# A third PSUM bank for the early maxima passes of two cross attentions

## What was changed

The early passes go round banks 3, 7 and 6. The semaphore `mx_free` starts at 3 in place of 2, and the passes of the attention phase, which took one credit off their count, no longer do; they go round three banks as before. VectorE zeroes bank 6 after the key phase: this was so in the first attention, and is new in the second, where the bank was zeroed only ahead of the self attention (L1867). VectorE waits for its own reduces ahead of either zeroing.

```diff
-        EARLY_BANKS = (3, 7)
+        EARLY_BANKS = (3, 7, 6)
         MAX_BANKS = (4, 5, 3)
...
         def max_bank(cx, count):
 
             if count < cx.early_total:
-                return bank(EARLY_BANKS[count % 2])
+                return bank(EARLY_BANKS[count % 3])
             return bank(MAX_BANKS[(count - cx.early_total) % 3])
...
                     k0, m = cx.spans[c]
-                    late = self.count >= cx.early_total
-                    nc.tensor.wait_ge(mx_free, self.w.up(mx_free) - (1 if late else 0))
+                    nc.tensor.wait_ge(mx_free, self.w.up(mx_free))
...
             keys_dve(w, x0, first, second, side)
+            nc.vector.wait_ge(mx_free, w.same(mx_free))
             link(w, nc.vector.memset(bank(6), 0.0))
             att_dve(w, x0, x0_finish, mx, lambda: x0_decay(w))
...
             keys_dve(w, x2, first, side=lambda j: mx.reduces(early[j]))
             nc.vector.sem_inc(x2_built, 1)
+            nc.vector.wait_ge(mx_free, w.same(mx_free))
+            link(w, nc.vector.memset(bank(6), 0.0))
             att_dve(w, x2, x2_finish, mx)
...
-                pool.sem_inc(mx_free, 2)
+                pool.sem_inc(mx_free, 3)
...
-                w.skip(mx_free, 2)
+                w.skip(mx_free, 3)
```

## What the kernel has to compute

```python
def _attend(q, k, v, k_mask=None):            # layer 0, 16 heads of 16
    scores = jnp.einsum('bqnd,bknd->bnqk', q, k) * scale
    ...
    probs = jax.nn.softmax(scores, axis=-1)
    return jnp.einsum('bnqk,bknd->bqnd', probs, v)
...
txt_x = _attend(q, k, v, k_mask)              # 1,344 context rows
img_x = _attend(q, k_img, v_img)              # the first 257 context rows
out = (txt_x + img_x).reshape(b, -1, n * d)
...
a_k = split_heads(adapter @ Wk, adapter_len)  # layer 2, 32 heads of 8
a_v = split_heads(adapter @ Wv, adapter_len)
a_scores = jnp.einsum('bhqd,bhkd->bhqk', q, a_k) * inv_sqrt_d
a_scores = jnp.tanh(gate) * jax.nn.softmax(a_scores.astype(jnp.float32), axis=-1)
attn_output = attn_output + jnp.einsum('bhqk,bhkd->bqhd', a_scores, a_v)
```

## Baseline

| what | before |
|---|---|
| time, median of 2 runs | 674.34 us (666.91 and 681.76) |
| the profiled execution | 666.91 us; span of its slowest core 665.1 us |
| TensorE matmul busy | 560.4 us (84%) |
| VectorE / ScalarE / GpSimd busy | 370.8 / 335.5 / 66.0 us |
| chain that ended last, by engine | PE 62%, DVE 18%, ACT 13% |
| 48 to 96 us (first attention, mostly keys) | PE busy 37.50, DVE 39.09, ACT 31.87 us; clock 0.86 |
| 460 to 513 us (second attention, mostly keys) | PE busy 43.80, DVE 43.26, ACT 30.12 us; clock 0.94 |
| TensorE's waits for a maxima bank, 40 to 84 us | 8.4 us, 6 times |
| the same, 448 to 502 us | 6.7 us, 6 times |

### One profiled run, no edit

The page is one execution under the profiler, slowest core; times in us unless marked ns, Lnnn a source line. Parts: engine busy times, 40 slices in busy tenths (PEclk is TensorE's granted clock), DMA queues, the critical chain, the costliest instruction groups (busy, mean ns, idle before and its releaser), DMA issues.

```text
span 665.1 us, 11064 instructions; the slowest of 8 cores (658.1 to 665.1 us)
## 1 busy us (share of the span) xinstructions
PE 560.4 (84%) x4295; PEld 365.8 (55%) x4296; DVE 370.8 (56%) x1026; ACT 335.5 (50%) x672; POOL 66.0 (10%) x106
## 2 busy tenths in 40 slices
PE   3598789999846789889999997879879999875798
PEld 1344434444335556646888885655434655564697
DVE  2658787874746732154333337766789896024512
ACT  1478637678813742154111124787545777943331
POOL 3122200000000000039000001202210000000031
PEclk9789869999967779989999999799998999969699
DMA  7940000000040000020545551000017000093000
GB/s 160 296 132 1 1 0 1 2 1 1 1 170 26 1 32 1 5 114 25 157 153 155 159 162 40 1 1 1 1 25 260 2 2 1 4 316 146 0 1 9
DMA packets 15956, 42.71 MB, mean 64 GB/s; under 512 B 2704, under 2 KB 4368, under 8 KB 15392
## 3 DMA queue, kind: packets, MB, share of 16 engines
q1 hardware_dynamic: 15904, 42.01, 20.2%
HBM read 41.87 MB, written 0.13 MB: 63 GB/s over the span
## 4 chain that ended last, share of the span: by engine, by line
PE 62%; DVE 18%; ACT 13%; issue 3%; DMA 2%; POOL 1%; SPq 0%; DVEq 0%; ACTq 0%; POOLq 0%
PE PS L623 7%; PE PS L655 7%; PE PS L639 5%; PE PS L495 4%; PE PS L1460 4%; PE PS L1449 4%; PE PS L1452 4%; ACT arena L718 4%; DVE arena L742 4%; PE PS L1490 3%; PE PS L342 3%; PE PS L1511 3%; PE PS L1494 2%; PE PS L1938 2%; DMA arena<-in_w_x 2%
## 5 line engine op out<-in xcount | busy, mean ns | idle before, releaser
L742 DVE TENSOR_REDUCE arena<-PS 128x1 f32<-128x401 f32 (+2 forms) x256 | 135.6, 570 | 16.7 <-PE PS L623 12.9
L718 ACT ACTIVATE arena<-PS 128x512 f32<-128x512 f32 (+2 forms) x216 | 117.1, 594 | 37.9 <-PE PS L639 35.9
L623 PE MATMUL PS<-arena 128*128 128x401 bf16 (+2 forms) x256 | 87.5, 359 | 19.3 <-DVE arena L742 17.0
L639 PE MATMUL PS<-arena 128*128 128x256 bf16 (+1 forms) x432 | 72.8, 278 | 0.2 <-ACT arena L718 0.2
L655 PE MATMUL PS<-arena 128*9 128x128 f32 (+4 forms) x1280 | 67.5, 313 | 1.5 <-ACT arena L718 0.9
L523 ACT ACTIVATE arena<-PS 128x1024 bf16<-128x1024 bf16 (+4 forms) x51 | 45.2, 888 | 39.9 <-PE PS L511 22.5
L623 PEld LDWEIGHTS PS<-arena 128*128 128x128 bf16 x256 | 24.8, 100 | 60.4 <-DVE arena L742 48.2
L639 PEld LDWEIGHTS PS<-arena 128*128 128x128 bf16 (+1 forms) x432 | 39.7, 100 | 22.9 <-issue 12.1
L1719 DVE TENSOR_TENSOR arena<-arena,PS 128x256 f32<-128x256 f32 x33 | 13.9, 422 | 64.1 <-PE PS L1455 57.0
L1563 ACT ACTIVATE arena<-PS 128x256 f32<-128x256 f32 x33 | 12.6, 384 | 72.2 <-PE PS L1449 72.2
L511 PEld LDWEIGHTS PS<-identb,arena 128*128 128x128 bf16 (+3 forms) x496 | 30.3, 101 | 21.3 <-issue 15.5
(11 more groups left out here) (314 smaller groups left out, 908.2 us busy)
## 6 DMA issues: line engine op xcount, KB each, us to landing
ring<-in_chunks_f SPq DMA_DIRECT2D x38, 416.0 KB, 3.3
arena<-in_chunks_f SPq DMA_DIRECT2D x20, 416.0 KB, 11.6
arena<-in_chunks_f SPq DMA_DIRECT2D x13, 288.0 KB, 7.8
arena<-in_mlp_f SPq DMA_DIRECT2D x1, 2048.0 KB, 8.9
ctxT<-in_ctxT SPq DMA_DIRECT2D x1, 1344.0 KB, 16.4
arena<-in_w_x SPq DMA_DIRECT2D x2, 512.0 KB, 10.8
qkvo_w<-in_w_f SPq DMA_DIRECT2D x1, 1024.0 KB, 13.4
arena<-in_down_f SPq DMA_DIRECT2D x1, 1024.0 KB, 10.9
```

The costliest lines, as they stand in the source:

```text
L623: nc.tensor.matmul(max_bank(cx, self.count)[:, 0:m], cx.QT[:, head, i * P:(i + 1) * P], cx.kT[:, head * 16 // cx.H, k0:k0 + m], start=True ...
L639: ins = nc.tensor.matmul(bank((2 * e + half) % 3)[:n, s % 2 * 256:s % 2 * 256 + 256], cx.kT[:, g * 4 + s, k0:k0 + n], cx.QTm[g % 2][:, s * ...
L718: nc.scalar.activation(cx.p[e % 2][:n, half * 512:half * 512 + 512], bank((2 * e + half) % 3)[:n, :], ACT.Exp).then_inc(p_ready, 1)
L742: nc.vector.tensor_reduce(cx.mpart[:, i, h, c:c + 1], max_bank(cx, self.count)[:, 0:m], AX.X, ALU.max).then_inc(mx_free, 1)
```

## On the chip

Slower: a run takes 1.4% more time than it did.

| | before | after |
|---|---|---|
| time, median | 681.59 us of 12 executions (665.78 to 693.96) | 675.87 us of 14 (674.08 to 677.04) |
| ratio of the compared executions | | 1.0145, 95% interval 1.0115 to 1.0174 |
| cores of the profiled execution | 658.1 to 665.1 us | 654.6 to 656.6 us (six cores), 672.0 us (two) |

By the ratio the kernel became 1.45% slower; by the two medians it became 0.8% faster (675.87 / 681.59 = 0.9916). The two differ because the ratio leaves out executions in which one die runs behind the other at a lower granted clock: that left the kernel before with its two executions near 666 us (its ten others took 679 to 694 us), and the changed kernel with five in which a pair of cores on each die ran behind.

A forecast was written before the change was run, and what follows sets the result against it. The chain of waits was taken to run through the second attention's key loop, where TensorE waits for a bank. Second attention -4.3 us and first -1.6 us gave -5.9, from 666.9 to 661.0 us; 661.5 us was taken, range 657.5 to 668 us.

The forecast's parts named there:

- from 666.9 us of the profiled execution: Whole kernel: the starting time from which the forecast takes 5.9 us, giving 661.0 us.
- way to a slower kernel: Both attentions: denser TensorE granted less clock (0.86 for 0.94, 0.78 for 0.86), adding 4.1 and 3.8 us, ending at 669 us.
- Second attention's loop: Second attention's key phase: third bank cuts the period from 4.40 to close to 3.3 us; four tiles save 4.4 us.
- Tail of that phase and its zeroing: Second attention: two later three-pass tiles give back VectorE's 0.39 us wait for transposes; new zeroing on VectorE costs 0.5 us.
- First attention: First attention's key phase: last tiles' 1.15 us transpose wait and about 0.5 us at first two three-pass tiles, saving 1.6 us.

## Afterwards

### Why the prediction was wrong

The forecast was 661.5 us, in 657.5 to 668; the measurement gave 675.87 us and a ratio of 1.0145.

**The step that failed: "from 666.9 us of the profiled execution".** It took for granted that the changed kernel would be measured at the granted clock of that profile. In all 14 executions of the changed kernel two to six cores had a mean clock of 0.88 to 0.89 in place of 0.91 to 0.93 and spanned 671 to 675 us, while the other cores spanned 654 to 658 us. In the traced one the two cores were granted 0.81 from 446.9 to 609 us. From the first copy of keys in the second attention to that attention's last addition they took 146.9 us where the other cores took 129.7: 17.2 us more, and this low clock is the main cause of the measured outcome. That is why the ratio came out at 1.0145: it sets the changed kernel beside two executions of the kernel before of 665.78 and 666.91 us, the second of which was traced and has no core below 0.918. The ten others of the kernel before took 679 to 694 us. With the same changed kernel measured again beside the kernel before, no core of either had the low clock, and it took 659.7 against 665.8 us, a ratio of 0.9907 (0.9890 to 0.9924).

**The clock as a cause of slowness was named, but as a price of the change.** The prediction's way to a slower kernel had 0.86 in place of 0.94 in the second attention, because TensorE is denser, and 669 us. A lower clock did decide the outcome, but the runs don't show it as the change's doing: in the trace it began 16 us ahead of that attention's first early pass; the kernel before had cores with low mean clocks too (cores 6 and 7 at 0.895 in an execution of 683.57 us); and with every key projection of the second attention made twice, four of seven executions had none of it. Why all 14 executions of the first measurement had it, and none of four in the second, stays open. In the first, 10 of 12 of the kernel before were long too (679 us or more), so 14 of 14 doesn't set the changed kernel apart; that the change makes the low clock somewhat more frequent is not excluded.

**Second attention's loop: right, a little small.** Forecast: period from 4.40 to 3.3 us, 4.4 us saved. Measured without the low clock: 3.12 us, 1.28 us less for each of four tiles, and 31.3 us from first to last key copy in place of 36.4, 5.1 us saved. TensorE's own work had been put at 3.30 us and VectorE's at 3.19, by taking each one's idle time from the period; with three passes in one piece, and their three reduces in 1.53 in place of 1.58 us, neither engine has idle time in 3.12 us.

**Tail of that phase and its zeroing: right, the zeroing a little small.** 0.4 us back and 0.5 us for the zeroing were forecast, 0.1 us in all. From the last key copy to the attention's last addition it went from 98.1 to 98.4 us; with the wait put back but the zeroing kept, from 98.1 to 98.9. So the zeroing costs about 0.8 us and the third bank gives 0.5 back.

**First attention: too small.** 1.6 us were forecast. With the third bank there alone the ratio was 0.9941, so 3.9 us. The zeroing that ends the key phase starts 1.6 us earlier with that change alone (medians of the cores, 81.05 and 79.45 us) and 1.0 us earlier with the whole change (80.05); that is near the forecast's size, though single cores of the kernel before differ by more (79.8 to 83.6 us). The rest was missed: from the zeroing to the attention's last addition it takes 102.3 to 102.6 us on all cores of the remeasured changed kernel, in place of 104.1 to 104.3 on six of eight before. It goes with TensorE being at half clock for less of the time behind the zeroing. The 12 us after the zeroing, on the slowest core before, on core 7 before, which took 102.7 us, and on the slowest core of the remeasured changed kernel (last figures: granted clock, DMA share, GB/s):

```profile
83.60:95.60 12.00, 9.90 (x35) 3.91 (x35) 10.84 (x25) 3.50 (x6) 0.00 (x0) 0.58 0.00 1
```

```profile
81.20:93.20 12.00, 9.63 (x46) 3.60 (x46) 11.12 (x27) 4.17 (x7) 0.00 (x0) 0.72 0.00 1
```

```profile
80.60:92.60 12.00, 10.08 (x45) 3.59 (x46) 11.36 (x26) 4.37 (x7) 0.00 (x0) 0.71 0.01 2
```

The clock is 0.71 in place of 0.58, and 45 matmuls are done in place of 35; core 7 shows that two banks can come to the same. What sets where the clock rises there stays open.

**A loss that was not forecast.** What follows the second attention grew from 80.0 to 81.6 us on seven cores of eight, with the third bank in the second attention alone too, and not with it in the first alone (80.1). Its instructions are the same. One core of the remeasured changed kernel took 78.9 us for it, and with the keys made from zeros four cores took 79.9 to 80.0 us and four 81.5 to 81.6. The second 20 us behind that attention's last addition, before and after:

```profile
605.00:625.00 20.00, 9.27 (x39) 6.34 (x38) 8.34 (x25) 7.57 (x15) 0.00 (x0) 0.74 0.01 2
```

```profile
595.50:615.50 20.00, 9.63 (x34) 6.45 (x34) 8.32 (x24) 6.01 (x12) 0.00 (x0) 0.68 0.11 42
```

The clock is 0.68 in place of 0.74 while TensorE is busy for half of the time: the clock falls at other points of the same work. The DMA engines are busier in this stretch (0.11 against 0.01), but that is not the loss: with the third bank in the first attention alone their share is 0.15 on core 0 in its second 20 us, and what follows takes 80.1 us there.

Medians over the cores sum to -1.0 (up to the first zeroing) - 1.7 (from there to the first attention's last addition) - 5.1 + 0.3 + 1.6 = -5.9 us, beside the 6.2 us of the ratio 0.9907. So the 5.9 us that the prediction took off in all came out in the sum, and in part by luck: the second attention's loop gave 0.7 us more than its 4.4 and the first attention 1.1 us more than its 1.6, and a loss of 1.6 us was missing.

### What to carry to other kernels

A ratio says what a change did only if both sides ran at the same granted clock: read the clock of each core, and compare cores without a low stretch with such cores, before a cause is looked for in the kernel. A third buffer pays where the row of the bound engine shows a wait that the buffer ends and the chain runs through it; its gain is the difference of the loop's period. Terms of 1 to 2 us come and go with the places where TensorE falls to half clock, even in stages that a change doesn't touch.

### What the runs showed of the hardware

Beside 1.2 and 2.4 GHz TensorE had a third granted level, 0.81, for 162 us (less two pieces at half clock) on two cores of a die while the other two had none of it, and both cores of the pair spanned 672.0 us. How often executions were long differed between measurements of the kernel before: 10 of 12 (judged by their times alone), and 3 of 14, 0 of 7 and 3 of 11, where the long ones have cores with mean clocks of 0.78 to 0.90 in place of 0.92 to 0.93. In the longest traced execution (748.83 us, key projections twice) all eight cores had it at some time, core 4 from 16 us on, core 6 only from 255 us.
